# Four lanes with a graph each, in place of one set of tiles, in a stack of graph layers

### What does this kernel compute?

```python
def _L0_gnn_ref(x, A_shape, w, a):
    s = x @ w @ a
    A = s[..., :, None] + s[..., None, :]
    A = jnp.tanh(A / 8.0) * 8.0
    A = jnp.where(A >= 0, A, 0.1 * A)
    A = jnp.exp(A) * A_shape
    A = A / jnp.sum(A, axis=-1, keepdims=True)
    A = A * jnp.sum(A_shape, axis=-1, keepdims=True)
    return A @ x @ w
def _L1_gnn_ref(x, adj, W1, b1, W2, b2, W3, b3):
    x = relu(adj @ (x @ W1) + b1)
    x = relu(adj @ (x @ W2) + b2)
    return adj @ (x @ W3) + b3
def _L2_gnn_ref(x, adj, W, b):
    A = jnp.maximum((adj != 0), eye)
    dinv = rsqrt(A.sum(-1))
    return jnp.tanh((dinv[:, None] * A * dinv[None, :]) @ (x @ W) + b)
def _L3_gnn_ref(x, adj, W):
    agg = adj @ x / jnp.maximum(adj.sum(-1, keepdims=True), 1e-6)
    return relu(concat([x, agg], 2) @ W.T)
x = _layernorm(x + _L0_gnn_ref(...))   # then the same with L1, L2 and L3
```

### What does the change do?

Lane k takes the graphs k, k+4, k+8 and so on, one at a time. A lane has its own tiles (`half` serves all split operands but `z`) and two PSUM banks, `even` and `odd`, which its products use in turn. A round of 160 slots is one graph in each lane; the lanes start 40 slots apart. An engine's order is that of the slot numbers that its operations were given; each engine has numbers of its own. All filler matmuls but the first 15 are gone. The operations on the data are the same.

```diff
-RING = 4
+LANES = 4
+SLOTS = 160
+START = (0, 40, 80, 120)
...
-        adjT_full = [sb(f"adjT_full{k}", [NT, N]) for k in range(2)]
-        gate = sb("gate", [NT, N])
-        ps_s, ps_adj, ps_ex, ps_l0, ps_l1, ps_l1b, ps_l2, ps_u = (
-            ctx.enter_context(nc.psum_tensor(n, [P, NT, F], F32))
...
+        adjT_full = lanes("adjT_full", [NT, N])
+        gate = lanes("gate", [NT, N])
+        half = [split(f"half{k}") for k in range(LANES)]
+        even = [ctx.enter_context(nc.psum_tensor(f"even{k}", [P, NT, F], F32)) for k in range(LANES)]
+        odd = [ctx.enter_context(nc.psum_tensor(f"odd{k}", [P, NT, F], F32)) for k in range(LANES)]
...
+            for q in (0, 1):
+                for s in range(SLOTS):
+                    step(q, s)
+            with eng.Fori(2, QUADS) as q:
+                for s in range(SLOTS):
+                    step(q, s)
+            for s in range(SLOTS):
+                step(QUADS, s)
...
+        def due(q, s, stage):
+            for k in range(LANES):
+                lag, at = divmod(START[k] + stage, SLOTS)
+                quad = q - lag
+                if at == s and (not isinstance(quad, int) or 0 <= quad < QUADS):
+                    yield k, quad, quad * LANES + k
...
 # TensorE
-                    if last(g):
-                        pe.wait_ge(adjT_ok, G)
-                        keep_warm(ps_adj, 30)
...
+                for k, quad, g in due(q, s, 94):
+                    pe.wait_ge(x1_lo, g + 1)
+                    pe.wait_ge(adj_lo, g + 1)
+                    product(odd[k], half[k], adjT[k], a1T_mm)
...
+                for k, quad, g in due(q, s, 103):
+                    pe.wait_ge(a1T_lo, g + 1)
+                    product(even[k], W1, half[k], h1_mm)
...
+                for k, quad, g in due(q, s, 163):
+                    pe.wait_ge(a2T_lo, g + 1)
+                    product(even[k], half[k], WG, agg_mm)
...
 # VectorE
+                for k, quad, g in due(q, s, 28):
+                    dve.wait_ge(gate_tanh, g + 1)
+                    dve.scalar_tensor_tensor(out=gate[k][:], in0=gate[k][:], scalar=0.1, in1=gate[k][:], op0=ALU.mult,
+                                             op1=ALU.max).then_inc(leaky_ok, 1)
...
+                for k, quad, g in due(q, s, 68):
+                    dve.wait_ge(a1T_hi, g + 1)
+                    rest(half[k][1][:], odd[k][:], half[k][0][:], a1T_lo)
...
+                for k, quad, g in due(q, s, 96):
+                    dve.wait_ge(adj_loaded[k], 16 * quad + 16)
...
+                    ins.then_inc(links_ok, 1)
...
+                for k, quad, g in due(q, s, 139):
+                    dve.wait_ge(agg_mm, g + 1)
...
+                    ins.then_inc(agg_scaled, 1)
+
+                for k, quad, g in due(q, s, 143):
+                    norm_mean_var(2, k, g)
...
 # GpSimd
+                for k, quad, g in due(q, s, 134):
+                    pool.wait_ge(agg_tanh, g + 1)
+                    pool.tensor_tensor(res[k][:], agg[k][:], xn[k][:], ALU.add).then_inc(res_ok[2], 1)
+
+                for k, quad, g in due(q, s, 135):
+                    norm_rstd(2, k, g)
```

More of the change, by code:

```diff
@@ L50, in split, with lanes @@
             return sb(name + "_hi", [NT, width], F32R), sb(name + "_lo", [NT, width], F32R)
+        def lanes(name, shape, dt=F32):
+            return [sb(f"{name}{k}", shape, dt) for k in range(LANES)]
         def sem(name):
@@ L94, in resnorm_gnn_stack @@
[L94 to L114, removed]
@@ L125, in resnorm_gnn_stack @@
[L125 to L130, removed]
+        x_in = lanes("x_in", [NT, F])
+        adj_in = lanes("adj_in", [NT, N])
+        adjT = [split(f"adjT{k}", N) for k in range(LANES)]
+        linkT = lanes("linkT", [NT, N], F32R)
+        adjT_full = lanes("adjT_full", [NT, N])
+        gate = lanes("gate", [NT, N])
@@ new lines, in resnorm_gnn_stack @@
+        eT = lanes("eT", [NT, N])
+        half = [split(f"half{k}") for k in range(LANES)]
+        z = [split(f"z{k}") for k in range(LANES)]
+        hT = lanes("hT", [NT, N])
+        res = lanes("res", [NT, F])
+        xn = lanes("xn", [NT, F])
+        x1_b3 = lanes("x1_b3", [NT, F])
+        agg = lanes("agg", [NT, F])
+        x4 = lanes("x4", [NT, F])
+        unread = lanes("unread", [NT, N])
+        unread_links = lanes("unread_links", [NT, N])
+        s_col = lanes("s_col", [NT])
@@ new lines, in resnorm_gnn_stack @@
+        rowsum = lanes("rowsum", [NT])
+        inv_deg = lanes("inv_deg", [NT])
+        esum = lanes("esum", [NT])
+        inv_esum = lanes("inv_esum", [NT])
+        ratio = lanes("ratio", [NT])
+        deg_floor = lanes("deg_floor", [NT])
+        links = lanes("links", [NT])
+        dinv = lanes("dinv", [NT])
+        wait_pad = lanes("wait_pad", [1])
+        stats = lanes("stats", [NT, 6])
+        mean_var = lanes("mean_var", [NT, 2])
+        var_eps = lanes("var_eps", [NT])
+        neg_mean = lanes("neg_mean", [NT])
@@ L131, in resnorm_gnn_stack @@
+        rstd = lanes("rstd", [NT])
+        shift = lanes("shift", [NT])
+        even = [ctx.enter_context(nc.psum_tensor(f"even{k}", [P, NT, F], F32)) for k in range(LANES)]
+        odd = [ctx.enter_context(nc.psum_tensor(f"odd{k}", [P, NT, F], F32)) for k in range(LANES)]
+        x_loaded = [sem(f"x_loaded{k}") for k in range(LANES)]
+        adj_loaded = [sem(f"adj_loaded{k}") for k in range(LANES)]
+        stored = [sem(f"stored{k}") for k in range(LANES)]
         WEIGHTS = ("w0", "w1", "w2", "w3", "wg", "wc")
@@ L144, in resnorm_gnn_stack @@
[L144 to L154, removed]
+            sem(n) for n in ("s_mm", "adjT_mm", "ExT_mm", "l0_mm", "a1T_mm", "h1_mm", "sup2_mm", "h2_mm", "sup3_mm",
+                             "o3_mm", "a2T_mm", "agg_mm", "x3T_mm", "z_mm", "u_mm", "v_mm"))
@@ new lines, in resnorm_gnn_stack @@
+        (s_ok, leaky_ok, e_full, links_ok, link_ok, esum_ok, inv_esum_ok, ratio_ok, floor_ok, inv_deg_ok, ExT_lo,
+         x1_lo, a1T_lo, sup2_lo, sup3_lo, msg_lo, a2T_lo, agg_scaled, x3T_lo, z_lo, v_ok) = (
+            sem(n) for n in ("s_ok", "leaky_ok", "e_full", "links_ok", "link_ok", "esum_ok", "inv_esum_ok",
+                             "ratio_ok", "floor_ok", "inv_deg_ok", "ExT_lo", "x1_lo", "a1T_lo", "sup2_lo", "sup3_lo",
+                             "msg_lo", "a2T_lo", "agg_scaled", "x3T_lo", "z_lo", "v_ok"))
@@ L169, in steps, with first_quad @@
         def steps(eng, step):
[L171 to L181, removed]
+            for q in (0, 1):
[12 more added lines that the diff above has]
+                    yield k, quad, quad * LANES + k
         def first(g):
             return isinstance(g, int) and g == 0
-        def last(g):
-            return isinstance(g, int) and g == G - 1
+        def first_quad(quad):
+            return isinstance(quad, int) and quad == 0
         @block.sync
         def _(sp):
+            x_q = x.rearrange("(q k) (t p) f -> q k p t f", k=LANES, p=P)
+            adj_q = adj.rearrange("(q k) (t p) f -> q k p t f", k=LANES, p=P)
+            out_q = out.rearrange("(q k) (t p) f -> q k p t f", k=LANES, p=P)
             def load(q, k):
@@ L229, in _, with step @@
                 sp.dma_start(bg_rows[:, t, :], rows(bg)).then_inc(biases_loaded, 16)
[L230 to L257, removed]
+            def step(q, s):
+                for k, quad, g in due(q, s, -121):
+                    if first_quad(quad):
+                        continue
+                    sp.wait_ge(adjT_mm, g + 1 - LANES)
+                    sp.wait_ge(rowsum_ok, g + 1 - LANES)
+                    sp.wait_ge(links_ok, g + 1 - LANES)
+                    sp.wait_ge(inv_deg_ok, g + 1 - LANES)
+                    sp.wait_ge(res_ok[0], g + 1 - LANES)
+                    load(quad, k)
+                for k, quad, g in due(q, s, 115):
+                    sp.wait_ge(x4_ok, g + 1)
+                    sp.dma_start(out_q[quad, k], x4[k][:]).then_inc(stored[k], 16)
+            for s in range(SLOTS):
+                step(0, s)
+            with sp.Fori(1, QUADS - 1) as q:
+                for s in range(SLOTS):
+                    step(q, s)
+            for q in (QUADS - 1, QUADS):
+                for s in range(SLOTS):
+                    step(q, s)
+            for k in range(LANES):
                 sp.wait_ge(stored[k], 16 * QUADS + 1)
@@ L267, in turn, with spread @@
                         mm = pe.transpose(dst[:, ct, rt * P:(rt + 1) * P], src[:, rt, ct * P:(ct + 1) * P], ident)
+                mm.then_inc(done, 1)
+            def spread(dst, col, done):
+                for rt in range(NT):
+                    mm = pe.transpose(dst[:, rt * P:(rt + 1) * P], col[:, rt:rt + 1].broadcast_to([P, P]), ident)
                 mm.then_inc(done, 1)
@@ L303, in turn_wc @@
                 pe.wait_ge(w_in["wc"], 16)
[L304 to L310, removed]
-                mm.then_inc(done, 1)
-            def step(t, q, k):
-                if live(t - 3):
```

(202 more changed lines are left out.)

649 lines of the change are left out of this document (130 added, 519 removed).

### What does the profiler show before the change?

The page is one execution under the profiler, slowest core; times in us unless marked ns, Lnnn a source line. Parts: engine busy times, 40 slices in busy tenths (PEclk is TensorE's granted clock), DMA queues, the critical chain, the costliest instruction groups (busy, mean ns, idle before and its releaser), DMA issues.

```text
span 701.3 us, 15429 instructions
## 1 busy us (share of the span) xinstructions
PE 671.1 (96%) x4948; PEld 645.0 (92%) x4948; DVE 609.2 (87%) x1840; ACT 491.8 (70%) x1062; POOL 345.9 (49%) x648
## 2 busy tenths in 40 slices
PE   6788999999999999999999999999999999999975
PEld 5677999999999999999999999999999999999965
DVE  6668999999999999999999999999999999987542
ACT  4456787777777877777778787777777877776541
POOL 2325545655455456554554565545545655445220
PEclk9999999999999999999999999999999999999996
DMA  8010111110011111100111111101111100000000
GB/s 262 31 31 30 33 46 46 46 45 34 11 45 45 45 45 45 45 32 13 45 45 45 45 45 45 38 7 45 45 45 45 45 15 15 15 7 10 16 20 26
DMA packets 29030, 27.94 MB, mean 40 GB/s; under 512 B 2256, under 2 KB 28752, under 8 KB 29008
## 3 DMA queue, kind: packets, MB, share of 16 engines
q1 hardware_dynamic: 29008, 27.67, 12.2%
HBM read 19.27 MB, written 8.39 MB: 39 GB/s over the span
## 4 chain that ended last, share of the span: by engine, by line
PE 89%; DVE 1%; POOL 1%; ACT 1%; issue 0%; ACTq 0%; POOLq 0%
PE ps_l L286 36%; PE ps_l1b L297 15%; PE ps_u L286 13%; PE ps_l1b L286 12%; PE ps_ex L297 7%; PE ps_l L267 2%; PE ps_adj L267 2%; PE ps_s L310 1%; PE ps_adj L275 1%; ACT x L472 0%; POOL rstd L966 0%; POOL rstd L977 0%; DVE sup_lo L653 0%; POOL res L959 0%; DVE stats L659 0%
## 5 line engine op out<-in xcount | busy, mean ns | idle before, releaser
L959 POOL TENSOR_TENSOR res<-agg,x 128x512 f32<-128x512 f32 x32 | 51.8, 1619 | 203.7 <-ACT agg L604 203.7
L472 ACT ACTIVATE x<-res,shift,rstd 128x256 f32<-128x256 f32 x256 | 136.2, 591 | 14.8 <-POOL shift L968 11.7
L659 DVE BATCH_NORM_STATS2 stats<-res 128x6 f32<-128x256 f32 x256 | 95.7, 416 | 2.5 <-POOL res L959 1.1
L297 PE MATMUL ps_ex<-eT_full,x_in 128*128 128x256 f32 x256 | 60.5, 379 | 0.1
L297 PE MATMUL ps_l1b<-w_raw,h1T_full 128*128 128x256 f32 x256 | 60.6, 379 | 0.0
L297 PE MATMUL ps_l1b<-w_raw,h2T_full 128*128 128x256 f32 x256 | 60.5, 379 | 0.0
L952 POOL TENSOR_TENSOR x_b<-x,b_rows 128x512 f32<-128x512 f32 x32 | 45.1, 1411 | 21.7 <-ACT x L472 21.7
L803 DVE SCALAR_TENSOR_TENSOR link_terms<-adj_in,eye 128x256 f32<-128x256 f32 x64 | 55.2, 901 | 0.0
L653 DVE TENSOR_TENSOR sup_lo<-ps_l1b,sup_hi 128x512 fp32r<-128x512 f32 x64 | 44.1, 689 | 10.3 <-ACT sup_hi L467 10.3
L467 ACT ACTIVATE a1T_hi<-ps_l 128x512 fp32r<-128x512 f32 x32 | 19.1, 598 | 47.1 <-PE ps_l L286 47.1
L297 PEld LDWEIGHTS ps_ex<-eT_full,x_in 128*128 128x128 f32 x256 | 46.2, 190 | 5.2 <-issue 0.2
(11 more groups left out here) (149 smaller groups left out, 2735.1 us busy)
## 6 DMA issues: line engine op xcount, KB each, us to landing
x_in<-in_x_dram SPq DMA_DIRECT2D x32, 256.0 KB, 2.7
adj_in<-in_adj_dram SPq DMA_DIRECT2D x32, 256.0 KB, 3.0
out_dram<-x SPq DMA_DIRECT2D x32, 256.0 KB, 3.0
w_raw<-in_L_gnn_W_dram SPq DMA_DIRECT2D x3, 256.0 KB, 6.1
wc_raw<-in_L_gnn_W_dram SPq DMA_DIRECT2D x1, 512.0 KB, 5.6
w_raw<-in_L_gnn_w_dram SPq DMA_DIRECT2D x1, 256.0 KB, 2.9
wg_raw<-in_L_gnn_W_dram SPq DMA_DIRECT2D x1, 256.0 KB, 6.6
b_rows<-in_L_gnn_b_dram SPq DMA_DIRECT2D x2, 128.0 KB, 5.2
```

Source lines behind the costliest of these rows:

```text
L297: mm = pe.matmul(dst[:, rt, :], left[:, ct, rt * P:(rt + 1) * P], right[:, ct, :], start=(ct == 0), stop=(ct == NT - 1), skip_group_check= ...
L472: ins = act.activation(dst[:, rt, :], res[n][:, rt, :], ACT.Identity, bias=shift[n][:, rt:rt + 1], scale=rstd[n][:, rt:rt + 1])
L659: ins = dve.bn_stats(stats[n][:, rt, :], res[n][:, rt, :])
L959: pool.tensor_tensor(res[2][:], agg[:], x2[slot % 2][:], ALU.add).then_inc(res_ok[2], 1)
```

### What were the times without the change?

| | before |
|---|---|
| time, median of 3 runs | 704.06 us (703.23 to 706.83) |
| profiled execution, time / span | 703.12 / 701.3 us |
| PE busy | 671.1 us (96%) |
| DVE busy | 609.2 us (87%) |
| ACT busy | 491.8 us (70%) |
| POOL busy | 345.9 us (49%) |
| chain that ended last | PE 89% |
| mean granted TensorE clock | 0.989 |

### What was expected?

The prediction took TensorE, with no idle time in mid-run, as the bound. It summed 704 + 13 (steady stall) - 18 (drain) + 3 (fill clock) = 702, took 699 us since the stall may partly hide, range 683 to 722.

### What happened to the run time?

Change in run time: +1.4%.

| | before | after |
|---|---|---|
| time, median | 704.71 us (703.23 to 706.83) | 715.41 us (713.38 to 716.02) |
| ratio after to before | | 1.0145 (95% interval 1.011 to 1.0179) |
| profiled execution, span | 701.3 us | 713.5 us |
| PE busy | 671.1 us (96%) | 674.0 us (94%) |
| DVE busy | 609.2 us (87%) | 571.9 us (80%) |

What follows compares the result with a forecast made beforehand.

Steps and rivals of the forecast that it cites:

- the side that was held less likely: Whole kernel: slower than before, given 0.39, against 0.47 for faster and 0.14 for same.
- The row on VectorE: Steady part: h1 waits for a1T_lo behind stats2 and leaky; about 5.7 us against 5.1 us of matmuls, 0.5 us a graph.
- the steady term: Middle of the run: TensorE stands about 0.5 us a graph, period 20.4 us, +13 us over some 27 graphs.
- The ends: Fill and drain: drain falls from 91.7 to about 74 us, -18 us; fill grows by 3 us for a lower clock.
- the forecast's sum of 702: Whole kernel: 704 + 13 - 18 + 3 = 702 us, taken as 699 since the stall may partly hide in gaps.
- The allowance for the clock: Fill: with the filler matmuls between sparse products gone, +3 us for a lower clock.
- The rival that was named: VectorE: links before agg delays the chain by 0.5 us or more; period 21 us, about 719 us; slower in all 0.39.

### Why was the prediction wrong?

**Outcome.** The kernel was forecast at 699 us, slightly faster, and took 715.41 us against 704.71: 1.4% slower. The measured time lies in the range of 683 to 722 us, on the side that was held less likely.

**Main cause.** The four lanes are slower because a graph takes TensorE 20.45 us in place of 20.02: 27 periods of 0.43 us are 11.6 of the 12.2 us by which the span grew. Two costs account for the 0.43 us, and each was taken away by itself. One is a wait of TensorE for VectorE ahead of h1: with the leaky step cut to 8 of 256 columns, which leaves a part of the computation out, the period fell by 0.28 us to 20.16. The other is a wider spacing of the matmuls, set by where the tiles lie: with 32 unused bytes ahead of the work tiles and 32 behind them the period fell by 0.18 us to 20.27. With both, and filler matmuls in the fill, the period was 20.01 us and the time 698.17 us.

**The row on VectorE: right.** The prediction had found that h1, the product of a1T with W1, waits for a1T_lo, the low part of a1T, which VectorE issues behind stats2 and leaky, and stats2 in turn waits for agg by way of ScalarE and GpSimd. It set a chain of 5.7 us against 5.1 us of matmuls, and gave 0.5 us a graph and +13 us. The chain measured 5.43 us and the matmuls 5.25; the stand of 0.18 us and a wider step between the next two starts cost 0.28 us a graph, 7.6 us over 27 periods. The chain was shorter above all because GpSimd's residual add took 1.29 us in place of the 1.62 us of the kernel before. That the steady term came out close in size (+13 against +11.6) was luck: a cost that the prediction had not listed, the spacing, stood in for the rest.

**The spacing of matmuls: missing.** The prediction priced products at the rate of the kernel before. In the lanes the same products start 120 ns apart in place of 118. Moving tiles by 32 bytes, with no instruction or wait changed, gave the 118 back. In the kernel before, 32 bytes made some products 113 ns and the whole kernel 695.77 us, 1.4% faster. So an edit that only renames and regroups tiles can move this kernel by about as much as the edit's order does. With 32 bytes put into each kernel the times are 695.77 us before and 710.18 after, so the lanes lose there too, by about 2%. Which placements are fast is not settled: the rule that was tried (operands that start at the same place within 64 bytes are slow) failed in the kernel before.

**The ends: the step that failed.** The prediction took 18 us off the drain, because fewer older graphs stand in the way of the last one, and charged the fill 3 us for a lower clock: -15 us together. The drain did fall, by 15.0 us, but the fill grew by 15.6, so the ends gave +0.6 us. With that in place of -15 the forecast's sum of 702 would have been 718. The shorter drain was for the most part no saving. A lane holds one graph, so lane 0's second graph starts behind v, the last product, of its first, while the kernel before starts its fifth graph ahead of that v. By the fifth score spread TensorE had issued 274 matmuls before and 374 after, fillers left out, and from the last spread on 488 and 387. So 100 matmuls, about 13.3 us of the work, only went from the end of the run to its start; the prediction took them off the one and did not add them to the other. What is left, about 2 us on either side, is small.

The allowance for the clock was the right kind of cost. Without the filler matmuls the granted clock fell to 0.50, the 1.2 GHz level, at 24 to 32 us, after TensorE had started nothing from 20 to 24 us; fillers put back in the fill alone kept it at 1.00 there and gave back 5.4 us. The Trainium skill, "TensorE: Matmul & The Clock Gate", says in "What's actually happening" that the idle state is the throttled one, which agrees with these two windows.

**The rival that was named.** It said that links on VectorE would delay agg and make the period 21 us. It did not: the period was 20.45 us, and in the kernel after VectorE had finished links and stood idle for 0.59 us before agg, until TensorE's product was there.

**Reordering.** With a1T_lo ahead of leaky on VectorE the kernel took 726.33 us and the period 20.71: the stand before h1 went away, and ExT, which needs the result of leaky, lost 0.34 us where h1 had lost 0.28. Where the results of a row of operations are all due at once, its order picks who is late; shortening the row took the wait away.

### What carries over to other kernels?

When a change alters how many pieces are in flight, book the fill and the drain together: count the work on each side of the cut, since a shorter drain can be work that went to the fill, here 15.0 against 15.6 us. In a steady loop bound by TensorE, count matmuls per window and read the distance between starts, not busy time: 588 and 602 in 80 us both showed a full engine. And before a time is put down to a new order of work, move the tiles by a few bytes: here 32 bytes put ahead of a group of tiles were worth 5 us in one kernel and 10 us in the other.

### What did the runs show of the hardware?

The distance between starts of float32r matmuls of 256 columns depended on where their tiles lay in SBUF: 120 ns, 118 ns, and 113 ns in some products of one kernel, all at a granted clock of 1.00. The Trainium skill, "TensorE: Matmul & The Clock Gate", gives in "Wait — 56ns, not 53.3ns?", for matmuls back to back at the higher clock, the columns over 2.4 GHz plus about 2.5 ns. By an estimate from that page this is 109 ns for 256 columns, below all three; the measurement decides. Here nearly every matmul has a weight load of its own (587 loads beside 588 matmuls in 80 us); no run shows whether that is the reason.

In the steady part VectorE's count of links needed 0.97 us a half before, as the mean of two unequal halves, and 0.42 us after, for the same instruction. In the kernel before GpSimd's bias add ran beside the slow half; the timelines of GpSimd and VectorE:

```profile
217.17 1.41 POOL L952 TENSOR_TENSOR x_b<-x,b_rows 128x512 f32<-128x512 f32 x1 [0.74 <-ACT x L472]
```

```profile
216.99 0.42 DVE L803 SCALAR_TENSOR_TENSOR link_terms<-adj_in,eye 128x256 f32<-128x256 f32 x1
...
217.33 1.52 DVE L803 SCALAR_TENSOR_TENSOR link_terms<-adj_in,eye 128x256 f32<-128x256 f32 x1
```

The half that started after GpSimd's add took 1.52 us, the one that started before it 0.42. In the kernel after the add has ended (306.43) when the first half starts:

```profile
305.13 1.30 POOL L766 TENSOR_TENSOR x_b<-xn,b_rows 128x512 f32<-128x512 f32 x1
```

```profile
306.61 0.41 DVE L635 SCALAR_TENSOR_TENSOR unread_links<-adj_in,eye 128x256 f32<-128x256 f32 x1
```

The Trainium skill, "SBUF — State Buffer", says in "Who interferes with whom" that a VectorE instruction with two SBUF inputs contends with a GpSimd instruction that reads SBUF; the rows agree. The new order keeps the two apart, which saves 1.1 us a graph and is most of why VectorE is less busy after (69.13 in place of 74.99 us in 80). The kernel was no faster for it; no run tells what it was worth by itself.
